# The last query block of a fused attention and expert kernel: scaling twelve heads during the last attention step, and the last four by token through TensorE transposes

**Profile.** How to read it: one execution, slowest core, us unless ns; L and a number is a source line. 1 busy time by engine, 2 the same in 40 slices (tenths; PEclk the granted TensorE clock), 3 DMA queues, 4 the chain that set the end, 5 groups by cost and what they waited for, 6 DMA issues and landing times.

```text
span 878.2 us, 11757 instructions
## 1 busy us (share of the span) xinstructions
PE 787.3 (90%) x4286; PEld 286.6 (33%) x4286; DVE 626.0 (71%) x1230; ACT 517.2 (59%) x1019; POOL 91.1 (10%) x91
## 2 busy tenths in 40 slices
PE   6687899999999999999999999999999999865940
PEld 4433223232233422232334232333343222444520
DVE  3478888888886588888856788888567878256410
ACT  3534577777775487777655777776566779330200
POOL 0034600000000000000000000000000000522761
PEclk8889699999999999999999999999999999997985
DMA  7798301010010020110100200101020340590235
GB/s 199 155 272 168 91 1 26 1 25 5 22 27 1 2 73 3 26 26 1 27 1 12 62 24 5 26 1 27 1 49 26 99 142 11 180 319 19 40 34 102
DMA packets 46405, 51.14 MB, mean 58 GB/s; under 512 B 8094, under 2 KB 43535, under 8 KB 45568
## 3 DMA queue, kind: packets, MB, share of 16 engines
q1 hardware_dynamic: 43516, 45.14, 19.7%
q0 software_dynamic: 2832, 5.25, 3.3%
HBM read 33.67 MB, written 16.24 MB: 57 GB/s over the span
## 4 chain that ended last, share of the span: by engine, by line
PE 76%; DVE 7%; DMA 6%; ACT 6%; issue 2%; SPq 1%; POOL 0%; POOLq 0%; ACTq 0%; DVEq 0%
PE ps_v L1209 23%; PE ps_s L1232 21%; PE ps_a L1153 17%; ACT region L777 3%; PE ps_m L1189 3%; PE ps_m L1183 3%; DVE cmax L881 2%; PE ps_s L1328 2%; DMA out<-x_in,token_slot 2%; PE ps_s L1116 2%; DMA q_scr<-cand_space 1%; PE ps_a L1157 1%; DMA bqk<-in_bqk 1%; PE ps_m L1179 1%; DVE xn L834 1%
## 5 line engine op out<-in xcount | busy, mean ns | idle before, releaser
L881 DVE TENSOR_REDUCE cmax<-ps_a 128x1 f32<-128x512 f32 x768 | 484.2, 682 | 114.0 <-PE ps_a L1153 113.5
L777 ACT ACTIVATE region<-ps_s 128x512 f32<-128x512 f32 (+1 forms) x807 | 420.4, 608 | 146.2 <-PE ps_s L1232 145.9
L1232 PE MATMUL ps_s<-region 99*128 99x512 bf16 (+1 forms) x807 | 306.2, 385 | 6.1 <-ACT region L777 5.0
L1153 PE MATMUL ps_a<-region 96*128 96x512 bf16 x768 | 294.6, 387 | 17.2 <-DMA region<-q_scr 9.9
L1209 PE MATMUL ps_v<-region 128*17 128x512 f32 (+1 forms) x1664 | 219.6, 600 | 0.7 <-ACT region L777 0.6
L1232 PEld LDWEIGHTS ps_s<-region 99*128 99x128 bf16 (+1 forms) x807 | 79.5, 99 | 228.5 <-ACT region L777 160.8
L1153 PEld LDWEIGHTS ps_a<-region 96*128 96x128 bf16 x768 | 76.0, 99 | 110.5 <-DVE cmax L881 49.3
L615 POOL DMA_INDIRECT token_slot<-cand_id_scr,place_slot x8 | 8.4, 1048 | 645.6 <-DVE place_slot L1032 643.4
L1209 PEld LDWEIGHTS ps_v<-region 128*17 128x17 f32 (+1 forms) x1664 | 27.6, 95 | 72.5 <-ACT region L777 66.3
L1104 PE MATMUL ps_s<-zeros 128*128 128x256 f32 x88 | 25.0, 446 | 14.5 <-DVE finalists L1021 13.3
L741 ACT ACTIVATE xn_t<-ps_m,b_sb 128x512 f32<-128x512 f32 x13 | 8.9, 687 | 37.0 <-PE ps_m L1183 37.0
(11 more groups left out here) (157 smaller groups left out, 465.5 us busy)
## 6 DMA issues: line engine op xcount, KB each, us to landing
region<-in_ew SPq DMA_DIRECT2D x10, 1024.0 KB, 11.5
region<-q_scr SPq DMA_DIRECT2D x16, 192.0 KB, 3.3
region<-k_scr SPq DMA_DIRECT2D x4, 600.4 KB, 7.5
x_in<-in_x SPq DMA_DIRECT2D x4, 512.0 KB, 9.8
region<-q_scr SPq DMA_DIRECT2D x16, 128.0 KB, 3.0
odd_sum<-zeros SPq DMA_DIRECT2D x1, 2048.0 KB, 10.6
att_raw<-pv_raw SPq DMA_DIRECT2D x64, 32.0 KB, 2.0
out<-x SPq DMA_DIRECT2D x4, 512.0 KB, 3.6
```

The source lines that it names most:

```text
L777: act.activation(probs[0:keys, (s.g * KT + kt) % 2, h, :], score_bank(s, j)[0:keys, :], ACT.Exp, scale=SCALE).then_inc(exp_done, 1)
L881: dve.reduce_max(into[:, h, t, c:c + 1], bank, AX.X).then_inc(a_free, 1)
L1153: last = pe.matmul(bank, q_rows[s.g][0:PARTS, h, cols], k_rows[s.g][0:PARTS, h, c * 512:(c + 1) * 512], start=True, stop=True)
L1232: pe.matmul(score_bank(s, j)[0:keys, :], k_rows[s.g][0:PARTS + 3, h, kt * 128:kt * 128 + keys], q_rows[s.g][0:PARTS + 3, h, :], start=True ...
```

**Timings so far.**

| what | value |
|---|---|
| median of 3 runs | 878.4 us (877.64 to 879.27) |
| the profiled execution's own time | 880.04 us |
| its span in the profile | 878.2 us |
| TensorE busy | 787.3 us (90%) |
| VectorE busy | 626.0 us (71%) |
| ScalarE busy | 517.2 us (59%) |
| 748 to 757 us: busy PE / DVE / ACT | 8.21 / 2.96 / 2.49 us |
| last product with v of step 15 | 749.95 to 751.05 us |
| last denominators: DMA issued, reciprocal starts | 751.69 us, 753.57 us |
| third round of top tokens (DVE) | 783.77 to 803.65 us |
| gathers on GpSimd (L615, first 16) | 754.27 to 775.3 us |

**Reference program.**

```python
# x: 2048 tokens x 256; ctx: 1601 keys x 192; 16 heads of 16
attn = softmax(q @ k.T / 4)                     # per head
out  = (attn @ v).reshape(N, 256)
h    = relu(out @ W1 + b1)                      # 256 -> 512
x    = x + tanh(g0) * (h @ W2 + b2)             # 512 -> 256
xn   = layernorm(x)
probs = softmax(xn @ Wg + bg, axis=tokens)      # 16 experts
vals, idx = top_k(probs.T, 64)                  # 64 tokens for each expert
y    = three linear layers of each expert on xn[idx], times vals
x    = x + tanh(g1) * zeros.at[idx].add(y)
```

**Modification.** For the last block the denominators of the first twelve heads (steps 12 to 14) are inverted by VectorE ahead of the first top round, and their spread matmuls run in step 15 at key tiles 8 and 9. VectorE multiplies by them between the first and the second top round. The last four heads (step 15) are transposed by TensorE to tokens on partitions, scaled there by VectorE with their own denominators, transposed back by matmuls and copied by ScalarE. The first halves of w1's products (k = 0, eight heads) stand among this on TensorE. The idle matmuls (`stay_awake(4)`, `stay_awake(8)`) at this place are taken out.

```diff
+LAST_BC_AT = {8: 0, 9: 1}
 # SyncE
+                if s.n0 == STEPS - 1:
+                    move_inverses(s)            # in step 15, after move_attention(step 14)
...
-            move_attention(last)
-            move_inverses(last)
+            wait(sp, pv_done, STEPS * KT)
             load_experts(2, 4)
 # ScalarE, after pv_copy(last)
+            act.wait_ge(heads_back, 1)
+            act.activation(att_t[HG * DH:128, 1, :], ps_s[HG * DH:128, 1, :], ACT.Copy).then_inc(heads_in, 1)
 # VectorE
+            def last_denominators():
+                dve.wait_ge(den_moved[0], NB * (NG // 2) * 16)
+                dve.wait_ge(den_moved[1], (NB * (NG // 2) - 1) * 16)
+                rows = (H - HG) * QB // 64
+                dve.reciprocal(den_inv[0:rows, :], den[0:rows, :]).then_inc(den_inverted, 1)
+            def last_broadcast(k):
+                b, rows = Step(STEPS - 1), 128 if k == 0 else HG * DH
...
+                wait(dve, spare_filled, b.use(f"bc{k}") + 1)
+                dve.tensor_tensor(out=att_t[0:rows, k, :], in0=ps_m[0:rows, :], in1=att_raw[0:rows, k, :],
+                                  op=ALU.mult).then_inc(spare_free, 1)
+            def last_heads():
+                dve.wait_ge(heads_turned, 1)
+                dve.reciprocal(head_inv, turned[:, :, DH]).then_inc(heads_inverted, 1)
+                dve.wait_ge(heads_inverted, 1)
+                dve.tensor_tensor(out=head_rows..., in0=turned[:, :, 0:DH], in1=head_inv..., op=ALU.mult
+                                  ).then_inc(heads_scaled, 1)
...
+            last_denominators()
             dve.wait_ge(chunk_in, 16)
             top_rounds(cand, cand_pos, chunk_logits, cand_ready)
             dve.tensor_scalar(cand_id, cand_pos, off[0:EX * NC, 0:1], None, ALU.add).then_inc(cand_ready, 1)
+            for k in range(2):
+                last_broadcast(k)
             dve.wait_ge(cand_e_in, 16)
             top_rounds(finalists[:, 0:TOP], early_pos, cand_e, early_step)
             dve.tensor_scalar(place[:, :], early_pos[:, :], off[0:EX, 1:2], None, ALU.add).then_inc(place_ready, 1)
+            last_heads()
             dve.wait_ge(slots_filled, 1)
-            dve.tensor_copy(place_slot[:, :], slots[:, 0:EX // 2]).then_inc(place_in, 1)
+            dve.tensor_copy(place_slot[:, :], early_slots).then_inc(place_in, 1)
-            denominators(last)
 # TensorE
+                    if s.n0 == STEPS - 1 and kt in LAST_BC_AT:
+                        last_broadcast(LAST_BC_AT[kt])
...
-            stay_awake(4)
+            last_w1(0, 0)
+            turn_heads()
             pe.wait_ge(place_ready, 1)
-            to_slots(place, 0)
-            stay_awake(8)
+            to_slots(place, early_slots)
+            last_w1(1, 0)
+            turn_heads_back()
+            last_w1(2, 0)
+            last_w1(3, 0)
+            pe.wait_ge(heads_in, 1)
+            for m in range(4):
+                last_w1(m, 1)
             for _, name in MLP_UNITS:
-                unit(past, name)
+                if name.startswith("w2_"):
+                    unit(past, name)
```

More of the change, by code:

```diff
@@ L325, in flamingo @@
         logit_stored = sem("logit_stored")
+        heads_turned, heads_inverted, heads_scaled, heads_back, heads_in = (
+            sem("heads_turned"), sem("heads_inverted"), sem("heads_scaled"), sem("heads_back"), sem("heads_in"))
         x2_free, xn2_free = sem("x2_free"), sem("xn2_free")
@@ L372, in flamingo @@
         exp_rsum = small[0:EX, 4:5]
-        slots = ps_a[:, 2, 0:EX]
+        slots, early_slots = ps_a[:, 2, 0:EX], ps_s[:, 2, 0:EX // 2]
+        turn_space = split_own[:, 1, 800:800 + QT * HG * (DH + 1)]
+        head_inv = turn_space[:, 0:QT * HG]
+        head_rows = turn_space[:, QT * HG:].rearrange("p (t n) -> p t n", t=QT)
+        turned = ps_s[:, 0, :].rearrange("p (u d) -> p u d", d=32)
         ps_t = [ps_a[:, 0, :], ps_a[:, 1, :], ps_v[:, :]]
@@ L492, in move_inverses @@
                 wait(sp, den_inverted, b.block(1))
-                sp.dma_start(rden[0:H, :], den_inv[:, :]).then_inc(rden_ready, 16)
+                heads = H if b.n0 < STEPS - 1 else H - HG
+                sp.dma_start(rden[0:heads, :], den_inv[0:heads * QB // 64, :]).then_inc(rden_ready, 16)
             def store_x2(b):
@@ L939, in denominators @@
                 dve.reciprocal(den_inv[:, :], den[:, :]).then_inc(den_inverted, 1)
+            def last_denominators():
[5 more added lines that the diff above has]
+                b, rows = Step(STEPS - 1), 128 if k == 0 else HG * DH
+                if k == 0:
+                    dve.wait_ge(att_moved[0], NB * (NG // 2) * ATT_DMAS)
+                    dve.wait_ge(att_moved[1], (NB * (NG // 2) - 1) * ATT_DMAS)
+                wait(dve, spare_filled, b.use(f"bc{k}") + 1)
[5 more added lines that the diff above has]
+                dve.wait_ge(heads_inverted, 1)
+                dve.tensor_tensor(out=head_rows.rearrange("p t (h d) -> p (t h) d", h=HG), in0=turned[:, :, 0:DH],
+                                  in1=head_inv.rearrange("p (u o) -> p u o", o=1).broadcast_to([128, QT * HG, DH]),
+                                  op=ALU.mult).then_inc(heads_scaled, 1)
             def router_stats(b, half):
@@ L1030, in _ @@
             dve.tensor_scalar(place[:, :], early_pos[:, :], off[0:EX, 1:2], None, ALU.add).then_inc(place_ready, 1)
+            last_heads()
             dve.wait_ge(slots_filled, 1)
-            dve.tensor_copy(place_slot[:, :], slots[:, 0:EX // 2]).then_inc(place_in, 1)
+            dve.tensor_copy(place_slot[:, :], early_slots).then_inc(place_in, 1)
             last, past = Step(STEPS - 1), Step(STEPS)
-            denominators(last)
             for _, name in MLP_UNITS:
+                if name.startswith("bc"):
+                    continue
                 unit(past, name)
@@ L1200, in unit, with last_broadcast, last_w1, turn_heads @@
                 last.then_inc(spare_filled, 1)
+            def last_broadcast(k):
+                b, rows = Step(STEPS - 1), 128 if k == 0 else HG * DH
+                wait(pe, spare_free, b.use(f"bc{k}"))
+                if k == 0:
+                    wait(pe, rden_ready, b.block(1, 16))
+                pe.matmul(ps_m[0:rows, :], spread[:, k, 0:rows], rden[:, :],
+                          start=True, stop=True).then_inc(spare_filled, 1)
+            def last_w1(m, k):
+                if (m, k) == (0, 0):
+                    wait(pe, spare_free, Step(STEPS - 1).use("w1_0"))
+                product = pe.matmul(tail_banks[m], w1_sb[:, k, m * 128:(m + 1) * 128], att_t[:, k, :],
+                                    start=k == 0, stop=k == 1)
+                if k:
+                    product.then_inc(spare_filled, 1)
+            def turn_heads():
+                pe.wait_ge(pv_out, STEPS)
+                for t in range(QT):
+                    last = pe.transpose(ps_s[:, 0, t * 128:(t + 1) * 128], pv_raw[:, 1, t * 128:(t + 1) * 128],
+                                        ident[:, :])
+                last.then_inc(heads_turned, 1)
+            def turn_heads_back():
+                pe.wait_ge(heads_scaled, 1)
+                for t in range(QT):
+                    last = pe.matmul(ps_s[HG * DH:128, 1, t * 128:(t + 1) * 128], head_rows[:, t, :], ident[:, :],
+                                     start=True, stop=True)
+                last.then_inc(heads_back, 1)
             def times_v(s, kt):
@@ L1267, in _, with to_slots @@
             times_v(last, KT - 1)
-            def to_slots(src, col):
+            def to_slots(src, into):
                 pairs = ident[0:EX, 0:EX].rearrange("p (a h) -> p h a", h=2)
                 for h in range(2):
-                    last = pe.matmul(slots[h * TOP:(h + 1) * TOP, col:col + EX // 2], src[:, :], pairs[:, h, :],
+                    last = pe.matmul(into[h * TOP:(h + 1) * TOP, :], src[:, :], pairs[:, h, :],
                                      start=True, stop=True)
                 last.then_inc(slots_filled, 1)
-            stay_awake(4)
+            last_w1(0, 0)
+            turn_heads()
             pe.wait_ge(place_ready, 1)
-            to_slots(place, 0)
-            stay_awake(8)
+            to_slots(place, early_slots)
[6 more added lines that the diff above has]
+                last_w1(m, 1)
             for _, name in MLP_UNITS:
-                unit(past, name)
+                if name.startswith("w2_"):
+                    unit(past, name)
             stay_awake(10)
@@ L1291, in _ @@
             pe.wait_ge(place_ready, 2)
-            to_slots(place, 0)
+            to_slots(place, slots[:, 0:EX // 2])
             pe.wait_ge(weight_ready, 2)
-            to_slots(weight, EX // 2)
+            to_slots(weight, slots[:, EX // 2:EX])
             stay_awake(5)
```

**Outcome.** The kernel needs nearly the same time, 0.47% more.

The kernel with the change takes 882.07 us (median of 6 runs, 880.74 to 883.01), the kernel before beside it 878.02 us: a ratio of 1.0047, with an interval of 1.0028 to 1.0066. It is slower by about 4 us.

What follows compares the result with a forecast made beforehand. The kernel before was taken as bound by denominators moved and inverted, spread, w1, w2, router, third top round. w2 1.2 us later and about 1.8 us of clock: in all +2.9, so 881.2 us, range 879.4 to 882.8.

Steps and rivals of the forecast that it cites:

- the first round begins 9.4 us later: VectorE's first top round waits for step 14's denominators and begins near 729.1 us instead of 719.72, 9.4 us later.
- The DMA's time from issue to reciprocal: DMA of step 14's denominators, issued at 726.70 us: 1.9 us to the reciprocal, which itself takes 0.55 us.
- the two spread matmuls at key tiles 8 and 9 hold the second round to 11.0 us later: Spread matmuls end near 742.5 and 745.4 us, so VectorE's second round begins near 746.1 instead of 735.10.
- w2 would begin 1.2 us later through the list behind `place`: TensorE after `place` at 761.4 us: `to_slots` 0.3, seven w1 products 6.0, turn back 0.6, relu 0.8; w2 near 769.1.
- TensorE idles 7.4 us and loses 1.8 us by its clock: TensorE idles from about 754 to 761.4 us without its idle matmuls; the granted clock's fall costs about 1.8 us.
- GpSimd's late gathers cost nothing: GpSimd's gathers start 8 us later but have 20 us of slack.
- the place that the prediction read: After the logits: clock fell from 1.00 to 0.50 some 3.4 us behind the last matmul, rose 3.6 us after work resumed.
- The way to a faster kernel that the prediction named: Second round overtakes, `place` before 752 us as VectorE's first wait is short; w2 near 760, 870.8 us; faster by over 0.2%: 0.06.

**Why the prediction was right.**

Times "from t0" count from ScalarE's copy of step 14's output in step 15 (726.05 us in the trace of before, 724.80 in that of after); up to there TensorE and ScalarE run the same lists in both kernels. `place` holds the slots of the early top tokens, the result of VectorE's second top round ("second round" below; the first one works on the 96 chunks). The spread matmuls copy the inverted denominators of the first twelve heads over the partitions, and VectorE multiplies by them between the two rounds.

Main cause, shown: VectorE's second top round begins 11.0 us later (20.05 instead of 9.05 us from t0), so `place` is ready 11.0 us later, and the scaling of the last four heads, seven of the eight w1 products and w2 stand behind it. With the inversion behind the first round and the spread matmuls three key tiles earlier, `place` came 5.9 us earlier than in the change and the kernel took 873.92 us, 4.2 us less than before; with `place` left late and only the scaling and the w1 products taken out from behind it, it took 873.86 us. All the transposes, products and copies of the change are in both. Of the 7.83 us by which w2 begins earlier in the first of them than in the change, 5.87 are `place`, and 1.96 the clock that TensorE lost while it waited for it.

- The prediction said that the first round begins 9.4 us later, because VectorE waits for the denominators of step 14. From t0 it is 9.26 us; the wait itself is 8.72 us. The DMA's time from issue to reciprocal, taken from the last block at 1.9 us, was 1.80. The Trainium skill ("SBUF — State Buffer", section "The DMA setup-cost knee") gives a DMA of any size a fixed cost of about 2 us; this trace agrees, with 1.80 us for 8 KB.
- It said that the two spread matmuls at key tiles 8 and 9 hold the second round to 11.0 us later. That was exact (20.05 us from t0, against 9.05 before). With the inversion alone put behind the first round the second round still began at 20.05 us from t0, and the time stayed at 882.68 us; with the spread matmuls alone moved, `place` gained only 1.6 us of the 11.0. Either of the two holds `place` by itself, so only with both taken away does it come much earlier. (The second of these runs took 878.60 us beside 876.93 of the kernel before; there TensorE stopped for 3.27 us in step 15, and `place` no longer set the time.)
- It said that w2 would begin 1.2 us later through the list behind `place`, summed as 7.7 us. That term was mis-sized: 8.54 us with the clock kept. The turn back is a matmul with the identity, not a transpose, and takes 1.02 us where 0.6 was put (four transposes of the same 128 columns take 0.60 us in the timeline); seven w1 products take 6.41 us, not 6.0, since the first of a run costs 1.05 instead of 0.86.
- It said that TensorE idles 7.4 us and loses 1.8 us by its clock. It idled 7.04 us, and lost 2.0 (10.50 us from `place` to w2, against 8.54): with 14 idle matmuls in the gap the granted clock stayed at 1.00, and the ratio to before fell from 1.0047 to 1.0024. The Trainium skill ("TensorE: Matmul & The Clock Gate", section "Why this matters for your kernels") warns of gaps between bursts of matmuls for the clock's sake; this trace agrees, with 1.00 falling to 0.50 in the gap. The 1.8 us is half of the 3.6 us that the clock took to rise again in the place that the prediction read; here it took 4.3. (Its fall there came 3.2 us behind the last matmul by the trace, 783.02 to about 786.2, and not 3.4.)
- It said that GpSimd's late gathers cost nothing. GpSimd still waited 25.7 us for the third round (30.5 before, so the slack was larger than the 20 us named), and with `place` left late the kernel could be made 4.2 us faster.

The sum came to +2.9 us and the measured difference is +4.05, w2's own +3.90. The 1.0 us that w2's start lacks is the mis-sized list (0.84) and the clock (0.16). That the time itself was missed by only 0.9 us is in part luck: the sum started from 878.4 us, and the kernel before took 878.02 beside the change. The way to a faster kernel that the prediction named, 870.8 us with `place` out of the way, was about 3 us too low: the two kernels in which nothing waited long for `place` took 873.9 us. (By the prediction's own rows, w2 at 760 instead of 767.96, it would have been 870.4.)

**What to carry to other kernels.**

In these kernels an engine works its list in order, and a short wait for data delays everything behind it: before a small piece of work is put ahead of a long one, or a chain's work behind it, read when its input lands and what stands further down. Here a reciprocal of 0.55 us, placed ahead of a 12 us round, and two matmuls placed a few tiles late delayed the whole tail of the program. Where two waits each hold the same instruction, taking away one of them brings little (0 and 1.6 us of 11.0 here).

When an engine's idle matmuls are removed because real work takes their place, check that the real work can run at that time: otherwise the clock is lost as well, which was 2.0 us here.

**What the runs showed of the hardware that had not been expected.**

- With the spread matmuls alone moved, a wait of 3.27 us on TensorE was enough for the granted clock to fall to 0.50 (at about 738.8 us, 2.5 us behind the last matmul, which ended at 736.24), and it stayed there until about 745.6. In the change it fell about 4.5 us behind the last matmul (753.12 to about 757.7). With the inversion alone moved TensorE idled just as long as in the change (7.05 and 7.04 us), but the clock fell 2.3 us behind the last matmul and came back 5.5 us after work resumed instead of 4.3, and from `place` to w2 it took 11.08 us instead of 10.50. So what a gap costs can't be told from its length alone.
- An f32 matmul of 128x256 takes 0.43 us at the full clock and stands as two records in the trace; the count of records is not the count of instructions in the program. Thirty of them, put into the gap of 7 us, stand as 60 records and took 13.1 us.
